# One pass of a fused GNN and mixture-of-experts kernel: the sum's chain over one more tick, first block's routing in three ticks

### What is the reference?

```python
x = x + gnn0(layernorm(x), adj)
x = x + ffn0(layernorm(x))   # experts chosen per batch: gelu(x W1) W2, two experts weighted and
                             # summed, then layer_norm(out + x, gamma, beta)
x = x + gnn1(layernorm(x))   # hom = norm * (adj @ ((x theta) * norm)), het = x W_h
                             # gate = sigmoid(x W_t + b_t); elu(gate * hom + (1 - gate) * het)
x = x + ffn1(layernorm(x))   # experts chosen per token: top 2 of 8 softmax(x router)
                             # sum of gate * (silu(x w1) * (x w3)) w2
```

### What does the change do?

The layer norm's scaling of the sum moves one tick later (`L_N = 2`), to the head of ACT's work of a tick, before the gelu, and every later step of a batch follows one tick later; the pass has 41 ticks in place of 40. The statistics of the finished rows (`third`) are read by POOL one tick after they are made. On DVE the order inside a tick is changed: the new X and its statistics come first, and the addition that waits for the exponential comes behind the first half of the sum. `oo` has one buffer in place of two, `yb` three for the sum. The first block's routing runs in the ticks 22 to 25 in place of 21 to 27, in larger pieces, and its scatter begins at tick 25 in place of 27 (the count from the routing's first tick is three in place of six).

```diff
@@ -229,7 +229,7 @@
         ajflat = AJ[:].rearrange("p a t s -> p (a t s)")
         NM = 8
         mn = ajflat.rearrange("p (a t c) -> p a t c", a=NM, t=T)
-        dd, oo = xbeta[:, 2:4], yb[:, 2:4]
+        dd, oo = xbeta[:, 2:4], yb[:, 3]
         W2s = wflat.rearrange("p (e c d) -> p e c d", e=E, c=FC)
         SR = [n * E for n in NTB]
         b2half = [b2flat[:, start * D:end * D] for start, end in of_b]
@@ -331,7 +331,7 @@
         PS_LOGITS, PS_LOAD, PS_INDEX, PS_HOT, PS_B1, PS_DENSE = range(1, 7)
         IN_PROBS, IN_INDEX, IN_HOT, IN_WEIGHT, IN_DENSE, IN_DENSE_T, IN_DONE = range(1, 8)
 
-        L_Y, L_SUM, L_X2, L_ZT, L_PR, L_HOM, L_O = 1, 1, 2, 3, 4, 4, 5
+        L_Y, L_SUM, L_N, L_X2, L_ZT, L_PR, L_HOM, L_O = 1, 1, 2, 3, 4, 5, 5, 6
         GROUP = 4
         ALONE = (B - L_O) // GROUP * GROUP
         LAST_GELU = B - 1
@@ -342,8 +342,8 @@
             exp_at[first + GROUP - 1 + L_O + 1] = [(first, GROUP)]
             for m in range(first, first + GROUP):
                 x3_at[m + GROUP + L_O + 1] = [m]
-        exp_at[LAST_GELU + 1] = [(ALONE, GROUP)]
-        for m in range(ALONE + GROUP, B):
+        exp_at[LAST_GELU + 1] = [(ALONE, LAST_GELU + 2 - L_O - ALONE)]
+        for m in range(LAST_GELU + 2 - L_O, B):
             exp_at[m + L_O] = [(m, 1)]
         after = max(x3_at) + 1
         assert after > LAST_GELU + 1
@@ -371,7 +371,8 @@
         turn_of_x = {xm: i for i, (u, z, xm) in enumerate(turns) if xm is not None}
 
         ROUTING = x3_tick[FIRST - 1] + 2
-        ROUTED = ROUTING + 6
+        RANKING = ROUTING + 2
+        ROUTED = ROUTING + 3
         PADS = [4, 8]
 
         def centred_at(t):
@@ -392,7 +393,7 @@
 
         def stats_at(t):
 
-            return ([t - L_X2] if 0 <= t - L_X2 < B else []), x3_at.get(t, [])
+            return ([t - L_X2] if 0 <= t - L_X2 < B else []), x3_at.get(t - 1, [])
 
         def ranks_at(b):
 
@@ -678,7 +679,8 @@
                     normalise(t, t - L_X2)
                 if 0 <= t - L_SUM < B:
                     pow_of_sum(t - L_SUM)
-                    with_beta(t - L_SUM)
+                if 0 <= t - L_N < B:
+                    with_beta(t - L_N)
                 if t == ROUTED:
                     gp.wait_ge(d_pad[0], PADS[0] * 16)
                 for j in dispatched_at(t):
@@ -800,7 +802,7 @@
             def scaled(n):
                 act.wait_ge(f_pow, n + 1)
                 for t in range(T):
-                    last = act.activation(yb[:, n % 2, t], yb[:, n % 2, t], ACT.Copy, scale=q[:, n % 4, 0, t:t + 1])
+                    last = act.activation(yb[:, n % 3, t], yb[:, n % 3, t], ACT.Copy, scale=q[:, n % 4, 0, t:t + 1])
                 last.then_inc(f_n, 1)
 
             def gelu(n):
@@ -859,10 +861,10 @@
                     act.wait_ge(c_wcp, 1)
                     act.activation(Wc[:].rearrange("p a c -> p (a c)"), ps[7][:, 0:3 * D], ACT.Copy)
                     act.activation(cols[:, 2:2 + E], ps[7][:, 3 * D:3 * D + E], ACT.Copy).then_inc(c_wc, 1)
+                if 0 <= t - L_N < B:
+                    scaled(t - L_N)
                 if t < B:
                     gelu(t)
-                if 0 <= t - L_SUM < B:
-                    scaled(t - L_SUM)
                 if t < B:
                     norm_rows(t)
                 for first, count in exp_at.get(t, []):
@@ -1187,7 +1189,7 @@
                 block = 0 if ms[0] < FIRST else 1
                 at, n = (ms[0] - of_b[block][0]) * T, len(ms) * T
                 dve.wait_ge(c_lgp, lg_done(ms[0]))
-                dve.wait_ge(c_pow, stats_before[x3_tick[ms[0]] + 1])
+                dve.wait_ge(c_pow, stats_before[x3_tick[ms[0]] + 2])
                 dve.tensor_tensor(lgt[block][:, at:at + n], ps[7][:, 0:n * E].rearrange("p (t e) -> p t e", e=E),
                                   rstd[:, B + ms[0]:B + ms[0] + len(ms)].rearrange("p b t -> p (b t)").unsqueeze(2).to_broadcast([P, n, E]), ALU.mult).then_inc(c_lg, 1)
 
@@ -1195,16 +1197,12 @@
                 n, k, m = t - L_SUM, t - L_X2, t - L_O
                 summed, second, mixed = 0 <= n < B, 0 <= k < B, 0 <= m < B
                 third = x3_at.get(t, [])
-                slot, v, w, o = t % 4, n % 2, k % 2, m % 2
+                slot, v, w, o = t % 4, n % 3, k % 3, m % 2
                 py = ps[1].rearrange("p (k t c) -> p k t c", k=K, t=T)
                 if t - 2 in x3_at:
                     logits(x3_at[t - 2])
                 if t == ROUTING:
                     route_logits(0)
-                for j in third:
-                    dve.wait_ge(c_exp, exp_count[j])
-                    dve.wait_ge(c_t2, j + 1)
-                    dve.tensor_tensor(tokens(X, j), tokens(X, j), mn[:, j % NM], ALU.add).then_inc(x3_rdy, 1)
                 if second:
 
                     dve.wait_ge(f_n, k + 1)
@@ -1219,19 +1217,18 @@
                 if second:
                     dve.wait_ge(f_gm, k + 1)
                     dve.wait_ge(f_xbeta, k + 1)
-                    dve.tensor_tensor(tokens(X, k), yb[:, w], xbeta[:, w], ALU.add).then_inc(x2_rdy, 1)
-                for at, j in enumerate(third):
-                    held(x3_rdy, j + 1, 1 + at)
-                    for i in range(T):
-                        dve.bn_stats(stc[:, slot % 2, 1 + at, i], X[:, j * T + i]).then_inc(c_st3, 1)
+                    dve.tensor_tensor(tokens(X, k), yb[:, w], xbeta[:, k % 2], ALU.add).then_inc(x2_rdy, 1)
+                if mixed:
+
+                    dve.wait_ge(c_o, m * 3 + 1)
+                    dve.scalar_tensor_tensor(dd[:, o], th[:, m % 3], 1.0, dd[:, o], ALU.add, ALU.mult).then_inc(c_o, 1)
                 if second:
                     held(x2_rdy, k + 1, 5)
                     for i in range(T):
                         dve.bn_stats(stc[:, slot % 2, 0, i], X[:, k * T + i]).then_inc(c_st, 1)
-                for at, j in enumerate(third):
-                    held(c_st3, j * 2 * T + (1 - at) * T, 3 + at)
-                    for i in range(T):
-                        dve.bn_aggr(mvc[:, slot, 1 + at, i], stc[:, slot % 2, 1 + at, i]).then_inc(c_st3, 1)
+                if mixed:
+                    dve.wait_ge(c_o, m * 3 + 2)
+                    dve.scalar_tensor_tensor(oo, dd[:, o], 0.5, het[:, m % 4], ALU.mult, ALU.add).then_inc(c_o, 1)
                 if second:
                     held(c_st, k * 2 * T + T, 6)
                     for i in range(T):
@@ -1240,30 +1237,35 @@
                     dve.wait_ge(f_xb, n + 1)
                     dve.wait_ge(f_y, n + 1)
                     dve.scalar_tensor_tensor(yb[:, v], py[:, 0], wk[:, n, 0:1], xb[:, n % 4], ALU.mult, ALU.add).then_inc(f_sum, 1)
-                if mixed:
-
-                    dve.wait_ge(c_o, m * 3 + 1)
-                    dve.scalar_tensor_tensor(dd[:, o], th[:, m % 3], 1.0, dd[:, o], ALU.add, ALU.mult).then_inc(c_o, 1)
+                for j in third:
+                    dve.wait_ge(c_exp, exp_count[j])
+                    dve.wait_ge(c_t2, j + 1)
+                    dve.tensor_tensor(tokens(X, j), tokens(X, j), mn[:, j % NM], ALU.add).then_inc(x3_rdy, 1)
                 if summed:
                     dve.wait_ge(f_sum, n * 2 + 1)
                     dve.scalar_tensor_tensor(yb[:, v], py[:, 1], wk[:, n, 1:2], yb[:, v], ALU.mult, ALU.add).then_inc(f_sum, 1)
                 if mixed:
-                    dve.wait_ge(c_o, m * 3 + 2)
-                    dve.scalar_tensor_tensor(oo[:, o], dd[:, o], 0.5, het[:, m % 4], ALU.mult, ALU.add).then_inc(c_o, 1)
+                    dve.wait_ge(c_o, m * 3 + 3)
+                    dve.tensor_scalar(mn[:, m % NM], oo, 0.0, None, ALU.min).then_inc(c_mn, 1)
+                for at, j in enumerate(third):
+                    held(x3_rdy, j + 1, 1 + at)
+                    for i in range(T):
+                        dve.bn_stats(stc[:, slot % 2, 1 + at, i], X[:, j * T + i]).then_inc(c_st3, 1)
                 if summed:
                     held(f_sum, n * 2 + 2)
                     for i in range(T):
-                        dve.bn_stats(st[:, v, i], yb[:, v, i]).then_inc(f_st, 1)
-                if mixed:
-                    dve.wait_ge(c_o, m * 3 + 3)
-                    dve.tensor_scalar(mn[:, m % NM], oo[:, o], 0.0, None, ALU.min).then_inc(c_mn, 1)
+                        dve.bn_stats(st[:, n % 2, i], yb[:, v, i]).then_inc(f_st, 1)
+                for at, j in enumerate(third):
+                    held(c_st3, j * 2 * T + (1 - at) * T, 3 + at)
+                    for i in range(T):
+                        dve.bn_aggr(mvc[:, (slot + 1) % 4, 1 + at, i], stc[:, slot % 2, 1 + at, i]).then_inc(c_st3, 1)
                 if summed:
                     held(f_st, n * 2 * T + T)
                     for i in range(T):
-                        dve.bn_aggr(mv[:, n % 4, i], st[:, v, i]).then_inc(f_st, 1)
+                        dve.bn_aggr(mv[:, n % 4, i], st[:, n % 2, i]).then_inc(f_st, 1)
                 if mixed:
```

(15 more changed lines are left out.)

### Where does the old version spend its time?

How to read it: one execution, slowest core, us unless ns; L and a number is a source line. 1 busy time by engine, 2 the same in 40 slices (tenths; PEclk the granted TensorE clock), 3 DMA queues, 4 the chain that set the end, 5 groups by cost and what they waited for, 6 DMA issues and landing times.

```text
span 857.4 us, 19811 instructions
## 1 busy us (share of the span) xinstructions
PE 713.4 (83%) x4334; PEld 577.1 (67%) x4335; DVE 511.7 (60%) x2543; ACT 456.1 (53%) x1167; POOL 557.1 (65%) x775
## 2 busy tenths in 40 slices
PE   4899988898878888887582699999999999999930
PEld 4788876676667666766451487787788887866620
DVE  4778942465756659885557555454545555555534
ACT  3566674665655656556441255555555555554420
POOL 6999963677566565687886677772444447777730
PEclk9999995999999999999796799999999999999975
DMA  6997534467765676551011244442222223333248
GB/s 166 304 287 238 174 133 124 146 166 153 160 135 113 167 140 157 135 123 48 22 42 51 71 115 113 111 115 69 57 57 57 59 57 86 93 91 89 81 139 281
DMA packets 118854, 105.56 MB, mean 123 GB/s; under 512 B 13565, under 2 KB 101371, under 8 KB 118793
## 3 DMA queue, kind: packets, MB, share of 16 engines
q1 hardware_dynamic: 107320, 84.88, 38.4%
q0 software_dynamic: 8480, 17.14, 6.4%
q10 hardware_dynamic: 2992, 2.88, 1.0%
HBM read 63.76 MB, written 41.61 MB: 123 GB/s over the span
## 4 chain that ended last, share of the span: by engine, by line
POOL 40%; PE 27%; issue 12%; DVE 11%; ACT 5%; DMA 4%; SPq 0%; POOLq 0%; ACTq 0%; DVEq 0%
POOL slots_dram L669 13%; PE PS L1580 7%; POOL z L662 6%; PE PS L1602 6%; PE PS L1603 6%; POOL rstd L655 4%; POOL q L593 3%; PE PS L1594 3%; POOL xx L606 3%; POOL q L641 3%; POOL rstd L611 2%; DVE rows_sb L1222 2%; DVE xbeta L1217 2%; DMA AT<-y_dram 1%; ACT yb L803 1%
## 5 line engine op out<-in xcount | busy, mean ns | idle before, releaser
L1305 DVE SCALAR_TENSOR_TENSOR xb<-PS,W2b 128x341 f32<-128x341 f32 x144 | 82.7, 574 | 145.0 <-ACT W2b L883 142.3
L694 POOL DMA_INDIRECT y_dram<-W2b,scatter_i x96 | 96.5, 1005 | 92.1 <-ACT W2b L893 78.0
L669 POOL DMA_INDIRECT slots_dram<-rows_sb,slot_i x128 | 125.3, 979 | 43.8 <-issue 37.4
L1580 PEld LDWEIGHTS PS<-w2T,yb 128*128 128x128 f32 (+1 forms) x864 | 113.0, 191 | 46.9 <-issue 39.6
L883 ACT ACTIVATE W2b<-PS,W2b 128x341 f32<-128x341 f32 x144 | 78.7, 546 | 108.6 <-PE PS L1603 108.2
L1580 PE MATMUL PS<-w2T,yb 128*128 (+1 forms) x864 | 124.7, 281 | 4.1 <-ACT yb L899 2.8
L1602 PE MATMUL PS<-w1T,W2b 128*128 x288 | 108.1, 457 | 0.0
L1603 PE MATMUL PS<-w3T,W2b 128*128 x288 | 107.5, 455 | 0.0
L893 ACT ACTIVATE W2b<-PS,gate 128x128 f32<-128x128 f32 x144 | 53.0, 368 | 66.7 <-PE PS L1580 38.4
L803 ACT ACTIVATE yb<-yb,q 128x128 f32<-128x128 f32 x64 | 22.2, 394 | 106.8 <-POOL q L641 106.8
L1603 PEld LDWEIGHTS PS<-w3T,W2b 128*128 128x128 f32 x288 | 55.3, 192 | 28.4 <-issue 1.1
(11 more groups left out here) (266 smaller groups left out, 1633.0 us busy)
## 6 DMA issues: line engine op xcount, KB each, us to landing
slots_dram<-pad_row SPq DMA_DIRECT2D x12, 798.0 KB, 8.3
W2b<-slots_dram SPq DMA_DIRECT2D x144, 66.5 KB
W1b<-in_L_ffn_W SPq DMA_DIRECT2D x72, 128.0 KB, 2.4
AJ<-in_adj SPq DMA_DIRECT2D x32, 256.0 KB, 4.2
adjT_dram<-AT SPq DMA_DIRECT2D x32, 256.0 KB, 3.9
W2b<-W_dram SPq DMA_DIRECT2D x64, 128.0 KB, 2.5
AT<-adjT_dram SPq DMA_DIRECT2D x32, 256.0 KB, 3.1
rows_sb<-in_x SPq DMA_DIRECT2D x32, 128.0 KB, 4.1
```

The costliest lines, as they stand in the source:

```text
L669: gp.indirect_dma_start(slots_dram, bass.IndirectOffsetOnAxis(ap=slot_i[:, j, k:k + 1].bitcast(mybir.dt.uint32), axis=0), rows_sb[:, j], N ...
L694: gp.indirect_dma_start(y_dram, bass.IndirectOffsetOnAxis(ap=scatter_i[:, m:m + 1].bitcast(mybir.dt.uint32), axis=0), YS[:, v], None, boun ...
L1305: dve.scalar_tensor_tensor(hh[:, v % 2, 0:H], ps[3 + v % 2][:, 0:H], XS[:, v, D + 4:D + 5], sg[:, v % 2], ALU.mult, ALU.mult).then_inc(e_h ...
L1580: last = pe.matmul(ps[6 + v % 2][:, 0:D], hhT[0:h, v % 2, c], w2T[0:h, bass.ds(e_of_y, 1), c].rearrange("p o d -> p (o d)"), start=(c == 0 ...
```

### How fast was the old version?

| what | before |
|---|---|
| median of 3 runs | 861.8 us (860.28 to 862.93) |
| profiled execution | 859.17 us |
| its span | 857.4 us |
| PE busy | 713.4 us (83%) |
| POOL busy | 557.1 us (65%) |
| DVE busy | 511.7 us (60%) |
| ACT busy | 456.1 us (53%) |
| chain that ended last | POOL 40%, PE 27%, issue 12%, DVE 11%, ACT 5%, DMA 4% |

### What did the forecast say?

The prediction took a ring over DVE, POOL and ACT, with no engine full, to set the pass's tick. Gains of 19, 6 and 3 us less 7 and 8 made 13 us, giving 848 us, between 837 and 861.

### Faster or slower?

Run time went up by 0.73%.

The changed kernel takes 868.3 us (median of 7 runs, 866.92 to 870.89) against 862.79 us (859.49 to 863.60) for the kernel before: a ratio of 1.0073 with a 95% interval of 1.0054 to 1.0091. It is slower, by about 5.5 us. The profiled execution took 867.26 us, its span is 865.5 us.

What follows compares the result with a forecast made beforehand.

Steps and rivals of the forecast that it cites:

- the carrying of the pass's sum to the end: Whole kernel: the pass's 13 us gain reaches the end, since routing and experts behind the pass are the same.
- The ring is cut and ticks fall to PE's 7.3 to 7.5 us: Pass: cutting the series over DVE, POOL and ACT shortens ticks, about 19 us from tick 10 to the scatter.
- Exponentials leave the chain: Pass, every fourth tick (11.1 us): the wait for the exponential no longer stands before DVE's new X.
- Scatters fill POOL, so little comes back there: Scatter ticks: POOL is nearly full (22.45 of 24.9 us), so only the exponentials' 3 us return, about 6 us over two.
- The routing in lumps: Routing on DVE in the pass: two ticks take about 7 us each on top of 5.7, costing 8 us more than hidden.
- the earlier scatter: Scatter moved up in the pass: shifts POOL's work more than it removes any, about 1.3 us each of two DMAs.
- The sum: Pass: 19 + 6 + 3 - 7 - 8 = 13 us gained.
- The rival that the prediction named: Pass: PE, ACT and DVE buffers hold ticks near 8 us, extra tick and lumps remain, about 870 us; slower given 0.10.
- first expert matmul to tick 10: Earlier ticks of the pass: they give 3 us.
- with one tick more: Pass: one more tick costs 7 us.

### Why was the prediction wrong?

The main cause of the slower time is a stage that the prediction left out of its sum. The change sets the pass's constant `L_ZT` from 3 to 4, and the first GNN layer's step on PE reads the same name. Its transposes of `z` moved one step later, into the step that needs them, and each step of that layer went from 3.3 to 3.9 us, since PE now waits 0.86 us in it for ACT. The pass began 20.3 us later. With that lag alone put back to 3 the changed kernel took 847.3 us in place of 868.3; with that lag alone put to 4 the kernel before took 885.0 us in place of 861.5.

- **The step that failed** is the carrying of the pass's sum to the end, on the ground that the routing and the experts behind the pass are the same. The stages behind it did stay nearly the same (2.0 us longer in the trace; the kernel before with the lag alone put to 4 had 6.3 us more there with no line of them changed), but the stage ahead of it was never asked about. Its term in the sum was nothing, without a reason given; the diff has no line in it, and it lost 20.3 us.
- **The ring is cut and ticks fall to PE's 7.3 to 7.5 us.** The size was right: between ticks 12 and 22 a tick lasts 7.5 us (75.2 us for ten), where ticks 10 to 21 lasted 8.7 us on average (95.8 us for eleven). But the floor that was named is not what the trace shows: PE works 6.9 us of a tick (at a granted clock of 1.00, where the 7.4 us before came at 0.94), and what a tick waits for is the ring that is left, in which DVE's new X waits for POOL's addition of beta (48.8 us in all). That this ring, too, comes to 7.5 us is luck. No run cut it, so that it sets the tick is read from the trace.
- **Exponentials leave the chain.** Right: before, every fourth tick took 11.1 us; after, four ticks with one exponential among them take 30.1 us.
- **Scatters fill POOL, so little comes back there.** Right: those ticks last 8.6 us, and POOL is busy for 62.95 of 69.1 us. Of the five ticks from 369.6 to 414.8 us of before, two of which held an exponential or waited behind one, the mean was 9.0 us. Even less came back than forecast, 3.4 us for 6.
- **The routing in lumps costs 8 us, and the earlier scatter only shifts work.** The lumps: right. The three ticks with them take 32.2 us, where the same ticks of the kernel before took 24.8, and the two long ones (12.4 and 12.2 us) stand 9.6 us above two plain ones. The scatter: not refuted, and not shown by itself. With the lag put back, routing spread over six ticks and a scatter three ticks later won 8.9 us between ticks 22 and 28 and lost 5.3 us at the end; that kernel changed both at once, and in those 8.9 us three tiles' scatters are gone as well. The whole difference, 844.1 against 847.3 us, is within the spread of the runs.
- **The sum.** The pass was forecast 13 us shorter and is 14.2 us shorter in the trace; the forecast of 848 us was the time of the kernel without the shared name, 847.3 us. The terms are near as well, though not each: the table below has them, cut at POOL's power for the rows' statistics in the same ticks of both kernels. The stretches are not quite those of the forecast, whose 19 us ran on to the scatter, so the lumps' 7.4 us are net of what shorter ticks gave beside them. Some of the closeness is luck: 5 us too little for the first ticks make up for some 4 us too much in the two stretches of shorter ticks.
- **The rival that the prediction named**, buffers that hold the ticks near 8 us for a total of about 870 us, came near the measured time for a reason that the trace excludes: the ticks did fall.

| stretch of the pass | before, us | after, us | gain, us | forecast, us |
|---|---|---|---|---|
| first expert matmul to tick 10 | 72.6 | 64.7 | 7.9 | 3 |
| ticks 10 to 22, the ring | 106.9 | 89.2 | 17.7 | 19 |
| ticks 22 to 25, the lumps | 24.8 | 32.2 | -7.4 | -8 |
| ticks 25 to 33, the scatter | 72.5 | 69.1 | 3.4 | 6 |
| tick 33 to the last power, with one tick more | 28.8 | 36.2 | -7.4 | -7 |

What is open: the change to the ring has two parts, the scaling one tick later and the exponential's wait moved back on DVE, and no run has one without the other, so what each gave is not shown. The first stage's own declaration gives the transposes a lag of 2, which neither kernel ran with; it wasn't tried here.

### What carries over to other kernels?

A changed constant acts wherever its name is read, not only where the diff stands: look up every reader of every name that a diff redefines, closures above all, which take the value that the name has when they run. When a change's time disagrees with its stage's trace, cut both spans at marks that both kernels share before explaining anything; here two marks gave +20.3, -14.2 and +2.0 us at once. In a software pipeline one step of lag too many can put a producer into its consumer's step, and an engine that works in order passes that wait on to whatever it does next, here a copy that frees a buffer.

### What did the runs show of the hardware?

DVE's addition that makes the new X (128x256 f32, both inputs in SBUF) took 0.86 us in 21 of its 32 executions in the pass, each with one of POOL's additions beside it, and 0.41 to 0.43 us in the other 11, where POOL was idle or issued a scatter. The timeline of the changed kernel, with POOL's addition beside it and, later, without:

```profile
325.17 0.73 POOL L631 TENSOR_TENSOR xb<-xb,b2b 128x256 f32<-128x256 f32 x1
325.31 0.86 DVE L1220 TENSOR_TENSOR rows_sb<-yb,xbeta 128x256 f32<-128x256 f32 x1 [1.79 <-POOL xbeta L635]
...
338.17 0.42 DVE L1220 TENSOR_TENSOR rows_sb<-yb,xbeta 128x256 f32<-128x256 f32 x1
```

It stands in the ring in which a tick of 7.5 us goes round, so some 0.44 us of it is this meeting of the two engines, an estimate from the two durations. The Trainium skill's page "SBUF — State Buffer", section "SBUF: two separate sides", says that a DVE operation with two SBUF inputs and a GpSimd operation that reads SBUF take a port pair in turn, the other waiting for the whole instruction; the two durations above agree with that, and no run here tested it by itself.
